# Extra matrix products in the waits of a decoder layer's feed-forward and cross attention (Trainium2, one core)

## The chip, the cores and the metric

The kernel runs on one core of one Trainium2 chip. The metric is the device time of one execution in microseconds (us); lower is better. The core has five engines that run at the same time and wait for one another by semaphores: TensorE (PE, matrix products; its weight loads are shown apart as PEld), VectorE (DVE), ScalarE (ACT), GpSimd (POOL) and SyncE (SP, which here issues most loads). TensorE writes to PSUM, eight banks of 512 f32 values per partition. TensorE's clock is 2.4 GHz at its full level and 1.2 GHz at the lower one; the profile gives it as the granted share of full speed (1.00 or 0.50).

## The reference

One decoder layer on x of 8 items x 128 tokens x 256 features, with a context of the same shape. Cut to its order of work:

```python
x = x + attn(layernorm(x))              # gated delta rule over 128 tokens, 16 heads,
                                        # then a feed-forward of width 1024:
#   x1 = xin + o @ wo
#   h2 = rmsnorm(x1, ln2_w)
#   attn = x1 + (silu(h2 @ w_gate) * (h2 @ w_up)) @ w_down
x = x + xattn(layernorm(x), ctx, ctx)   # 8 heads: softmax(q^T k / sqrt(d)) v, features on the rows
x = x + ffn(layernorm(x))               # 64 experts, the best 4 per token, and a shared expert
```

## The kernel before

The kernel is written engine by engine, in blocks. A block (`nc.Block()`) holds one instruction list per engine; within a list the order is fixed by hand, and all engines leave a block together, through a barrier at its end. The blocks are, in order: preparation, the delta rule (`build_delta`, most of the time), feed-forward (`build_mlp`), cross attention (`build_cross`) and the experts (`build_experts`).

**Feed-forward, `build_mlp`.** TensorE finishes the output projection (line 1218: 16 products of 128x256 onto sums begun earlier). VectorE adds x (L1252), ScalarE squares and sums (L1272), GpSimd makes the inverse root (L1290, L1292), VectorE scales (L1255), in two halves of four items each (`HB` is 4). TensorE transposes the result (L1225), waiting for each item (`h2_made`); ScalarE copies it out with the weights of `ln2` (L1277), which it first waits for (`x_in`). Then come eight chunks of gate and up products, each 128x128 by 128x512 in f32 (L1236), ScalarE's silu (L1283) and VectorE's product (L1259), and at the end the down products (L1242) with VectorE's additions (L1263).

**Cross attention, `build_cross`.** GpSimd first clears a few tiles (L1389 to L1396, nine increments of `fixed_made`), VectorE takes the statistics of the layer norm (L1300, L1303), and SyncE loads the context and then the first seven groups of expert weights. For each item b, TensorE makes `scores` in four steps u (L1428; products of 32 rows), VectorE the negated maxima (L1535), TensorE transposes these (`maxima_T`, L1437), VectorE puts them into the queries (L1543). Then TensorE makes the scores once more, transposed (`scores_T`, L1455, four steps), ScalarE the exponentials (L1513), TensorE `values` (L1467; products of 32 columns), and VectorE divides and adds (L1547 to L1551). `ctx_T` (L1445) transposes the context. The list on TensorE is software-pipelined: before the loop it handles item 0's `ctx_T`, its four `scores` and its `maxima_T`; in the loop it interleaves item b's `scores_T` and `values` with item b+1's `scores`. In the last item (`more` is false) nothing stands in their place.

**Experts, `build_experts`.** Statistics (L1300 again, L1303), normalising (L1876), transposes (L1699), routing, then 16 groups of four experts. This block is not touched.

A product of f32 operands shows as two records of TensorE in the trace (L1236: 64 products, 128 records).

Of the kernel before, what the change touches and what calls it, by code (L numbers as in the profile page):

```python
# [19 lines left out]
P = 128  # L20
# [5 lines left out]
HALF = TOK // 2  # L26
# [89 lines left out]
class Room:  # L116
# [5 lines left out]
    def take(self, *shape):  # L122
        n = 1
        for s in shape:
            n *= s
        v = self.arena[:, self.at:self.at + n]
        self.at += n
        assert self.at <= self.arena.shape[1], self.at
        if len(shape) == 2:
            v = v.rearrange("p (a b) -> p a b", b=shape[1])  # L130
        elif len(shape) == 3:
            v = v.rearrange("p (a b c) -> p a b c", b=shape[1], c=shape[2])
        elif len(shape) == 4:
            v = v.rearrange("p (a b c d) -> p a b c d", b=shape[1], c=shape[2], d=shape[3])
        return v


def halves(v):
# [1024 lines left out]
def build_mlp(nc, a, fixed, room, ps, wo, wo_in):  # L1163

    consts, x0, o_all, x1 = fixed["consts"], fixed["x0"], fixed["o_all"], fixed["x1"]
# [12 lines left out]
    HB = B // 2  # L1178
# [3 lines left out]
    with ExitStack() as ctx:  # L1182
# [10 lines left out]
        @block.sync  # L1193
        def _(sp):
            sp.dma_start(w_gate, a["w_gate"].rearrange("(k p) n -> p k n", p=P)).then_inc(w_in, 16)
            sp.dma_start(w_up, a["w_up"].rearrange("(k p) n -> p k n", p=P)).then_inc(w_in, 16)
            sp.dma_start(w_down, a["w_down"].rearrange("(c p) n -> p c n", p=P)).then_inc(w_in, 16)
            sp.dma_start(xr, a["x"].rearrange("b t d -> t b d")).then_inc(x_in, 16)
            with nc.allow_non_contiguous_dma(reason="256 single weights, feature on partition"):
                for k in range(KD):  # L1200
                    sp.dma_start(ln2[:, k:k + 1], a["ln2_w"].rearrange("(k p o) -> k p o", p=P, o=1)[k]).then_inc(x_in, 16)

        def tok_cols(b):
            return ps[:, b * D:(b + 1) * D]
# [9 lines left out]
        @block.tensor  # L1214
        def _(pe):
            for b in range(B):
                for h in range(PROJ, H):
                    last = nc.tensor.matmul(tok_cols(b), o_all[:, h, b * P:(b + 1) * P], wo[:, h, :],
                                            start=False, stop=(h == H - 1 and b % 2 == 1))
                if b % 2:  # L1220
                    last.then_inc(oproj_done, 1)
            for b in range(B):
                pe.wait_ge(h2_made, b + 1)
                for k in range(KD):
                    last = nc.tensor.transpose(hps[:, k, b * P:(b + 1) * P], h2[:, b, k * P:(k + 1) * P], ident)  # L1225
                if b % HB == HB - 1:
                    last.then_inc(h2T_done, 1)
            pe.wait_ge(w_in, 48)
            for c in range(NI):
                if c >= 2:  # L1230
                    pe.wait_ge(m_made, c - 1)
                for w, dst, done in ((w_gate, gate_ps(c), gate_done), (w_up, up_ps(c), up_done)):
                    for n in range(2):
                        pe.wait_ge(h2T_made, KD * (n + 1))
                        for k in range(KD):
                            last = nc.tensor.matmul(dst[:, n * HALF:(n + 1) * HALF], w[:, k, c * P:(c + 1) * P],  # L1236
                                                    h2T[:, k, n * HALF:(n + 1) * HALF], start=(k == 0), stop=(k == KD - 1))
                    last.then_inc(done, 1)
            pe.wait_ge(m_made, NI)
            for b in range(B):  # L1240
                for c in range(NI):
                    last = nc.tensor.matmul(tok_cols(b), mT[:, c, b * P:(b + 1) * P], w_down[:, c, :],  # L1242
                                            start=(c == 0), stop=(c == NI - 1))
                if b % 2:
                    last.then_inc(down_done, 1)

        @block.vector
        def _(dve):
# [75 lines left out]
def build_cross(nc, a, fixed, room, ps, ring, ring_in):  # L1324
# [6 lines left out]
    consts, x1, mhalf = fixed["consts"], fixed["x1"], fixed["mhalf"]  # L1331
# [19 lines left out]
    def bank(i):  # L1351
        return ps[:, i * HALF:(i + 1) * HALF]
# [5 lines left out]
    val = bank(7)  # L1358

    with ExitStack() as ctx:  # L1360
# [56 lines left out]
        @block.tensor  # L1417
        def _(pe):
            def scores(b, u):

                qh, cp = u // 2, u % 2
                pe.wait_ge(y_made, 2 * b + 2)
                pe.wait_ge(ctx_in(b), 16)
                need(pe, max_made, 4 * b + u - 1)
                for slot, par in ((0, 1), (1, 0)):
                    for i in range(2):
                        r = slice((2 * cp + i) * C, (2 * cp + i + 1) * C)
                        last = nc.tensor.matmul(bank(2 * (u % 2) + i)[:, slot * D:(slot + 1) * D], yq[par][b % 2][r, qh * P:(qh + 1) * P],  # L1428
                                                cb[r, b, :], start=True, stop=True, tile_position=((2 * cp + i) * C, 0))
                last.then_inc(s_done, 1)  # L1430

            def maxima_T(b):
                need(pe, vT_made, 2 * b + 2)
                need(pe, qa_made, 2 * b)
                for qh in range(2):
                    pe.wait_ge(max_made, 4 * b + 2 * qh + 2)
                    last = nc.tensor.transpose(mT_ps[:, qh * P:(qh + 1) * P], nm[:, qh, :], ident)  # L1437
                last.then_inc(mT_done, 1)

            def ctx_T(b):  # L1440
                pe.wait_ge(ctx_in(b), 16)
                need(pe, qa_made, 2 * b)
                need(pe, vT_made, 2 * b)
                for l in range(2):
                    last = nc.tensor.transpose(cT_ps[:, l * P:(l + 1) * P], cb[:, b, l * P:(l + 1) * P], ident)  # L1445
                last.then_inc(cT_done, 1)

            def scores_T(b, par, cp):
                pe.wait_ge(qa_made, 2 * b + par + 1)
                pe.wait_ge(ca_made, 2 * b + par + 1)  # L1450
                need(pe, exp_made, 4 * b + 2 * par + cp)
                for l in range(2):
                    for i in range(2):
                        r = slice((2 * cp + i) * C, (2 * cp + i + 1) * C)
                        last = nc.tensor.matmul(bank(4 + i)[:, l * D:(l + 1) * D], ca[par][b % 2][r, l * P:(l + 1) * P], qa[par][r, :],  # L1455
                                                start=True, stop=True, tile_position=((2 * cp + i) * C, 0))
                last.then_inc(sT_done, 1)

            def values(b, par, part):

                pe.wait_ge(exp_made, 4 * b + 2 * par + 2)
                pe.wait_ge(vT_made, 2 * b + 2)
                need(pe, x2_made, b)
                for l in range(2):
                    for c in range(NC):
                        lhs = ones[par] if part else vT[par][b % 2][:, l, c * C:(c + 1) * C]
                        last = nc.tensor.matmul(val[c * C:(c + 1) * C, part * D:(part + 1) * D], lhs, pT[par][:, c, l, :],  # L1467
                                                start=(part == 0 and par == 0 and l == 0), stop=(part == 1 and par == 1 and l == 1),
                                                tile_position=(0, c * C))
                if part:  # L1470
                    last.then_inc(val_done if par else half_done, 1)

            pe.wait_ge(fixed_made, 9)
            ctx_T(0)
            for u in range(4):
                scores(0, u)
            maxima_T(0)
            for b in range(B):
                more = b + 1 < B
                scores_T(b, 0, 0)  # L1480
                if more:
                    scores(b + 1, 0)
                scores_T(b, 0, 1)
                if more:
                    scores(b + 1, 1)
                    ctx_T(b + 1)
                scores_T(b, 1, 0)
                if more:
                    scores(b + 1, 2)
                values(b, 0, 0)  # L1490
                values(b, 0, 1)
                scores_T(b, 1, 1)
                if more:
                    scores(b + 1, 3)
                values(b, 1, 0)
                if more:
                    maxima_T(b + 1)
                values(b, 1, 1)

        @block.scalar  # L1500
        def _(act):
# [561 lines left out]
```

## Time and profile before

| what | value |
|---|---|
| runs, device time | 1109.33 us median of 3 (1108.75 to 1110.88) |
| the profiled execution, device time | 1104.52 us |
| its span, from the first instruction to the last | 1102.7 us |
| mean granted TensorE clock | 0.955 |
| TensorE busy | 969.9 us, 88% of the span |
| VectorE, ScalarE, GpSimd busy | 656.0, 500.7, 440.6 us |
| feed-forward block | 720.1 to 823.8 us |
| cross attention block | 823.8 to 956.5 us |
| expert block | 956.5 us to the end |

The engines' busy times are shares of the whole span and overlap. Busy is not the same as fast: at the lower clock a product takes twice as long and is busy all that time. Times in the rows below count from the span's start.

### The profile page before, as it was taken

To read this page: it belongs to the slowest core of one execution; us is meant where nothing else is said; L and a number is where in the kernel's file an instruction comes from. 1 tells how busy PE (TensorE), PEld (TensorE's weight loads), DVE (VectorE), ACT (ScalarE), POOL (GpSimd) and SP (SyncE) were. 2 spreads that over 40 slices of the span, in tenths; PEclk is the share of its full clock that TensorE was granted. 3 is DMA by queue.
4 is the path that set the end of the run, shared out by engine and by line. 5 is a ranking of instruction groups with operands and counts; after the bars stand their busy time and mean duration, and the time that the engine had idled before them with its cause. 6 is when DMAs were issued, how large, how long until landed. Compare 5 with 4: busy or idle time off the path is not lost. (4 is left out here: it accounts for less than half of the span.)

```text
span 1102.7 us, 26101 instructions
## 1 busy us (share of the span) xinstructions
PE 969.9 (88%) x10729; PEld 656.9 (60%) x10745; DVE 656.0 (59%) x1072; ACT 500.7 (45%) x1354; POOL 440.6 (40%) x517
## 2 busy tenths in 40 slices
PE   3767999999999999999999789979987999599987
PEld 1444567656765676567656658854474666356654
DVE  3146877897789778977897752011123666464442
ACT  1256667767676767666767640021101333222221
POOL 1344567566756675667566522020004221014000
PEclk9788999999999999999999999989995999799998
DMA  2000000000000000000000010040009920119993
GB/s 73 22 11 11 16 18 10 14 16 18 9 15 17 18 9 15 15 19 9 14 16 10 4 63 18 1 153 0 1 12 294 266 69 1 34 58 277 266 252 106
DMA packets 53046, 62.01 MB, mean 56 GB/s; under 512 B 5120, under 2 KB 45504, under 8 KB 52928
## 3 DMA queue, kind: packets, MB, share of 16 engines
q1 hardware_dynamic: 51072, 56.67, 19.0%
q0 software_dynamic: 768, 2.62, 0.8%
q8 instruction: 86, 1.41, 0.5%
q10 hardware_dynamic: 1088, 1.05, 0.3%
q14 instruction: 32, 0.26, 0.1%
HBM read 57.97 MB, written 2.36 MB: 55 GB/s over the span
## 5 line engine op out<-in xcount | busy, mean ns | idle before, releaser
L497 PE MATMUL psum<-arena 128*128 128x128 f32 (+2 forms) x2048 | 218.6, 255 | 13.4 <-DVE arena L961 7.7
L497 PEld LDWEIGHTS psum<-arena 128*128 128x128 f32 (+2 forms) x2048 | 194.0, 159 | 53.5 <-issue 32.6
L491 PE MATMUL psum<-arena 128*128 128x512 f32 x384 | 184.1, 610 | 13.2 <-POOL arena L1070 8.2
L916 DVE SCALAR_TENSOR_TENSOR arena<-psum,arena 128x1016 f32<-128x1016 f32 x144 | 180.3, 1252 | 13.6 <-ACT arena L848 12.3
L1078 POOL TENSOR_TENSOR arena<-arena 128x512 f32<-128x512 f32 x64 | 81.2, 1270 | 167.2 <-ACT arena L810 88.8
L491 PEld LDWEIGHTS psum<-arena 128*128 128x128 f32 x384 | 68.2, 194 | 74.9 <-issue 65.9
L1113 POOL TENSOR_TENSOR arena<-arena 128x1024 bf16<-128x1024 f32 x48 | 89.5, 1893 | 1.3
L818 ACT ACTIVATE arena<-psum 128x128 f32<-128x128 f32 x256 | 66.7, 274 | 26.4 <-PE psum L587 25.9
L510 PEld LDWEIGHTS psum<-arena 32*32 32x32 f16 x4096 | 35.0, 89 | 68.2 <-issue 61.2
L1513 ACT ACTIVATE arena<-psum 128x1024 f32<-128x1024 f32 x32 | 32.8, 1026 | 82.7 <-PE psum L1455 82.7
L965 DVE TENSOR_TENSOR arena<-arena,psum 128x512 f32<-128x512 f32 x64 | 43.3, 676 | 42.7 <-PE psum L497 42.7
L1535 DVE TENSOR_REDUCE arena<-psum 128x4 f32<-128x1024 f32 x32 | 39.0, 1224 | 46.0 <-PE psum L1428 46.0
L510 PE MATMUL psum<-arena 32*32 32x32 f16 x4096 | 47.4, 173 | 21.4 <-DVE arena L934 17.8
L1236 PE MATMUL psum<-arena 128*128 128x512 f32 x128 | 57.4, 612 | 3.5 <-ACT arena L1277 3.5
L502 PE MATMUL psum<-arena 128*128 128x128 f32 x384 | 57.4, 290 | 1.2 <-POOL arena L1125 1.1
L1141 POOL TENSOR_TENSOR arena<-arena 128x1024 f32<-128x1024 f32 x16 | 37.7, 2356 | 45.8 <-ACT arena L894 45.8
L818 ACT ACTIVATION_READ_ACCUMULATOR arena<-psum 128x1 f32 x256 | 52.9, 207 | 0.2
L961 DVE TENSOR_TENSOR arena<-arena,psum 128x512 bf16<-128x512 f32 x64 | 43.5, 681 | 15.4 <-PE psum L497 15.4
L502 PEld LDWEIGHTS psum<-arena 128*128 128x128 f32 x384 | 45.2, 147 | 10.2 <-issue 6.8
L1790 PE MATMUL psum<-arena 128*128 128x256 bf16 x384 | 48.5, 278 | 2.6 <-DVE arena L1963 2.6
L663 PE MATMUL psum<-arena 128*128 128x256 f32 x224 | 50.4, 380 | 0.0
L587 PE MATMUL psum<-arena 128*128 128x128 f32 x256 | 43.0, 293 | 8.2 <-ACT arena L853 4.7
(227 smaller groups left out, 1719.6 us busy)
## 6 DMA issues: line engine op xcount, KB each, us to landing
arena<-in_e_gate SPq DMA_DIRECT2D x16, 768.0 KB, 16.0
arena<-in_e_up SPq DMA_DIRECT2D x16, 768.0 KB, 17.8
arena<-in_e_down SPq DMA_DIRECT2D x16, 768.0 KB, 18.4
arena<-in_x SPq DMA_DIRECT2D x2, 1024.0 KB, 8.8
arena<-in_wk SPq DMA_DIRECT2D x16, 128.0 KB, 2.2
arena<-in_wq SPq DMA_DIRECT2D x16, 128.0 KB, 2.2
arena<-in_wv SPq DMA_DIRECT2D x16, 128.0 KB, 2.2
arena<-in_wo SPq DMA_DIRECT2D x4, 512.0 KB, 5.6
```

What stands on the lines that cost most here:

```text
L491: last = nc.tensor.matmul(cols(dst, n), w[:, k, :], hT[:, k, n * HALF:(n + 1) * HALF], start=(k == 0), stop=(k == KD - 1))
L497: last = nc.tensor.matmul(dst[:, b, :], lhs(b), rhs(b), start=True, stop=True)
L502: last = nc.tensor.transpose(dst[:, b, :], src(b), ident)
L510: last = nc.tensor.matmul(dst[s, b, :], lhs[s, b, :], rhs[s, b, :], start=True, stop=True, tile_position=(q * QB, q * QB))
L663: nc.tensor.matmul(tok_cols(b), o_all[:, head, b * P:(b + 1) * P], wo[:, head, :], start=(head == 0 and b % 2 == 0), stop=False)
L818: last = nc.scalar.activation(scrap[:, n * HB + b, :], turned[:, b, :], ACT.Square, accum_out=sums[:, n * HB + b:n * HB + b + 1])
L916: nc.vector.scalar_tensor_tensor(conv[:, :, shift:], src[:, :, :P - shift], taps[:, 3 - shift:4 - shift], conv[:, :, shift:], ALU.mult, AL ...
L961: nc.vector.tensor_tensor(bank(r16, n), bank(rest, n), bank(pd, n), ALU.subtract).then_inc(r_made[n], 1)
L1078: nc.gpsimd.tensor_tensor(bank(rest, n), bank(vp[other], n), bank(u, n), ALU.subtract).then_inc(rest_made[n], 1)
L1113: nc.gpsimd.tensor_tensor(gm16[i], over_b(incl, P), gpart[:, i, 0:B].unsqueeze(2).broadcast_to([P, B, P]), ALU.mult).then_inc(gm_made, 1)
L1236: last = nc.tensor.matmul(dst[:, n * HALF:(n + 1) * HALF], w[:, k, c * P:(c + 1) * P], h2T[:, k, n * HALF:(n + 1) * HALF], start=(k == 0), ...
L1790: last = nc.tensor.matmul(acc[:, b, :], back[g % 2][:, b * P:(b + 1) * P], yp[g % 2][:, p, :], start=False, stop=(g == NG - 1 and p == PAR ...
```

## The change

A helper `keep_busy` issues products of two constant tiles that nobody reads, into PSUM banks that nobody needs at that moment. They carry no semaphore; TensorE executes them in its order like any other product. There are 48 of them: in feed-forward 2 before each half of the transposes, 4 after them and 4 after the last down product; in cross attention 6 before and 6 after the first `ctx_T`, 2 after each of item 0's four `scores`, 2 after its `maxima_T`, 2 after three of the four `scores_T` of the last item, and 8 after the last `values`.

```diff
+def keep_busy(nc, fixed, dst, n):
+
+    consts = fixed["consts"]
+    for _ in range(n):
+        nc.tensor.matmul(dst, consts[:, 0:P], consts[:, 0:HALF], start=True, stop=True)
+
...
             for b in range(B):
+                if b % HB == 0:
+                    keep_busy(nc, fixed, ps[:, 5 * HALF:6 * HALF], 2)
                 pe.wait_ge(h2_made, b + 1)
                 for k in range(KD):
                     last = nc.tensor.transpose(hps[:, k, b * P:(b + 1) * P], h2[:, b, k * P:(k + 1) * P], ident)
                 if b % HB == HB - 1:
                     last.then_inc(h2T_done, 1)
+            keep_busy(nc, fixed, ps[:, 3 * HALF:4 * HALF], 4)
             pe.wait_ge(w_in, 48)
...
                 if b % 2:
                     last.then_inc(down_done, 1)
+            keep_busy(nc, fixed, ps[:, 7 * HALF:8 * HALF], 4)
...
             pe.wait_ge(fixed_made, 9)
+            keep_busy(nc, fixed, val, 6)
             ctx_T(0)
+            keep_busy(nc, fixed, val, 6)
             for u in range(4):
                 scores(0, u)
+                keep_busy(nc, fixed, val, 2)
             maxima_T(0)
+            keep_busy(nc, fixed, val, 2)
             for b in range(B):
                 more = b + 1 < B
                 scores_T(b, 0, 0)
                 if more:
                     scores(b + 1, 0)
+                else:
+                    keep_busy(nc, fixed, bank(0), 2)
                 scores_T(b, 0, 1)
                 if more:
                     scores(b + 1, 1)
                     ctx_T(b + 1)
+                else:
+                    keep_busy(nc, fixed, bank(0), 2)
                 scores_T(b, 1, 0)
...
                 scores_T(b, 1, 1)
                 if more:
                     scores(b + 1, 3)
+                else:
+                    keep_busy(nc, fixed, bank(0), 2)
                 values(b, 1, 0)
                 if more:
                     maxima_T(b + 1)
                 values(b, 1, 1)
+            keep_busy(nc, fixed, bank(0), 8)
```

## Rows read from the trace of the kernel before

**Rows 1.** Page, granted TensorE clock in 40 slices of the span, in tenths.
```profile
PEclk9788999999999999999999999989995999799998
```

**Rows 2.** The chain that ended last, its first work: start, us, engine, line.
```profile
956.55 2.71 DVE arena L1300 x8
```

**Rows 3.** Timeline around two barriers: start, us, engine, line; idle before, releaser.
```profile
707.15 12.25 PE L663 MATMUL psum<-arena 128*128 128x256 f32 x56
720.11 0.37 SPq L1195 DMA_DIRECT2D arena<-in_w_gate  x1
...
821.84 1.03 PE L1242 MATMUL psum<-arena 128*128 128x256 f32 x4
822.90 0.69 DVE L1263 TENSOR_TENSOR arena<-arena,psum 128x512 f32<-128x512 f32 x1 [6.22 <-PE psum L1242]
823.85 0.31 POOL L1389 MEMSET arena<- 128x256 f32 x1 [84.53 <-POOLq L1182]
```

**Rows 4.** Line 1236, 742 to 790 us: durations, first and last start.
```profile
L1236 PE MATMUL psum<-arena x114: 592/592/593, 741.5 to 790.0; 128*128 128x512 f32 x114
```

**Rows 5.** Timeline of feed-forward's start, TensorE and ScalarE.
```profile
720.14 7.14 PE L1218 MATMUL psum<-arena 128*128 128x256 f32 x32 [0.74 <-PEq L109]
728.40 1.23 PE L1225 MATMUL psum<-arena 128*128 128x128 f32 x8 [1.11 <-DVE arena L1255]
730.72 1.97 PE L1225 MATMUL psum<-arena 128*128 128x128 f32 x8 [1.09 <-DVE arena L1255]
734.77 2.42 ACT L1277 ACTIVATE arena<-psum,arena 128x512 f32<-128x512 f32 x4 [5.88 <-DMA arena<-in_ln_w]
736.18 57.40 PE L1236 MATMUL psum<-arena 128*128 128x512 f32 x128 [3.49 <-ACT arena L1277]
```

**Rows 6.** Busy us by stretch: PE, PEld, DVE, ACT, POOL; granted clock; DMA share, GB/s.
```profile
736.00:739.00 3.00, 2.82 (x4) 1.30 (x5) 0.00 (x0) 1.19 (x3) 3.00 (x1) 0.50 0.02 5
739.00:742.00 3.00, 3.00 (x7) 1.25 (x6) 0.00 (x0) 0.00 (x0) 0.32 (x1) 0.72 0.00 0
```

**Rows 7.** Expert stage's transposes: a row of the timeline, two of the stretches.
```profile
962.40 3.67 PE L1699 MATMUL psum<-arena 128*128 128x128 f32 x16 [3.27 <-DVE arena L1876]
...
962.40:965.90 3.50, 3.50 (x17) 3.46 (x18) 2.21 (x7) 1.79 (x3) 0.00 (x0) 0.50 0.09 32
965.90:969.40 3.50, 3.50 (x33) 3.50 (x33) 0.00 (x0) 0.60 (x1) 0.00 (x0) 0.99 0.80 272
```

**Rows 8.** Timeline of cross attention before its loop.
```profile
825.35 0.16 POOL L1396 MEMSET arena<- 128x16 f32 x2
841.65 2.08 PE L1455 MATMUL psum<-arena 32*128 32x256 f32 x8 [0.58 <-DVE arena L1543]
```

**Rows 9.** Timeline of TensorE in the loop's second item, cut at 875 us.
```profile
861.26 1.13 PE L1455 MATMUL psum<-arena 32*128 32x256 f32 x8
...
866.89 1.06 PE L1428 MATMUL psum<-arena 32*128 32x256 f32 x8
867.88 1.94 PE L1467 MATMUL psum<-arena 128*32 128x256 f32 x32
...
874.38 0.92 PE L1455 MATMUL psum<-arena 32*128 32x256 f32 x6
```

**Rows 10.** Stretches of the loop's first item.
```profile
853.00:856.00 3.00, 3.00 (x33) 1.38 (x32) 1.23 (x1) 0.00 (x0) 0.00 (x0) 0.50 1.06 254
856.00:859.00 3.00, 2.73 (x28) 1.60 (x24) 0.33 (x1) 1.02 (x1) 1.05 (x2) 0.88 1.07 332
```

**Rows 11.** Timeline of the loop's last item and the barrier behind it.
```profile
939.98 1.13 PE L1455 MATMUL psum<-arena 32*128 32x256 f32 x8
951.49 1.94 PE L1467 MATMUL psum<-arena 128*32 128x256 f32 x32 [1.12 <-ACT arena L1513]
955.81 0.42 DVE L1551 TENSOR_TENSOR arena<-arena 128x256 f32<-128x256 f32 x1
956.50 0.48 SPq L1661 DMA_DIRECT2D arena<-in_w_router  x1
```

## The prediction

> **What bounds the kernel now.** I read the profile from the outside in. First the granted TensorE clock over forty slices of 27.6 us [rows 1]: it is at full speed nearly everywhere, and the two stages that the change touches (the feed-forward block, 720 to 823 us, and cross attention, 824 to 956 us) have one bad slice, the 31st, 827 to 855 us, at 5 tenths. There TensorE runs at 1.2 GHz instead of 2.4. So the prize is small and its place is known. Then the chain that ended last [rows 2]: it can be followed back to 956.55 us, the start of the expert stage, and no further, because there every engine leaves a common barrier. What the change does before 956.5 us thus reaches the end only as a shift of that barrier, and the 146 us behind it are untouched. I therefore read the two barriers next [rows 3]. At 823.85 us GpSimd starts the first operation of cross attention after 84.53 us of idleness and is released from the barrier; TensorE's last product had ended at 821.84 + 1.03 = 822.87 and VectorE's last addition at 822.90 + 0.69 = 823.59. At the barrier before, TensorE's products end at 707.15 + 12.25 = 719.40 and the next stage's first load is issued at 720.11: that load waits for nothing but the barrier. So a stage ends when its slowest engine is done, TensorE included, and products that nobody reads count there like any others.
>
> **The price of one filler.** A filler is a 128x128 by 128x512 product in f32. The feed-forward products have the same shape: at full clock 114 records start in 790.0 - 741.5 = 48.5 us, 0.429 us apart [rows 4], and a product is two records, so a filler takes 0.86 us. At half the clock it takes twice that, 1.7 us. There are 12 in feed-forward and 36 in cross attention, 41 us of TensorE; only what falls into waits is free. TensorE executes in order, so whatever stands behind a filler waits for it; the change adds no semaphore.
>
> **Feed-forward, start.** The projection ends at 720.14 + 7.14 = 727.28 [rows 5]. Then come two fillers (1.72), four tokens' transposes (1.23), two fillers (1.72), the other transposes (1.23 at full clock; now 1.97), four fillers (3.43): 9.33 us, to 736.61. The first feed-forward product started at 736.18, so it comes 0.43 us later. Later transposes cost nothing of their own: ScalarE, who copies them, waits for a load until 734.77 anyway. In return the clock holds. Today it is 0.50 in 736 to 739 and 0.72 on average in 739 to 742 [rows 6], so it rose at about 742 - 3 x 0.22 / 0.50 = 740.7: 4.5 us of products at half speed, 2.25 us lost. Net **-1.8 us**; bounds -2.25 (fillers wholly hidden) and about +3 (the last fillers at half clock).
>
> For that the transposes must not count as idleness. In the expert stage 16 transposes from 962.40 are all that TensorE does until 965.9, at clock 0.50, and right after them it is 0.99 [rows 7]: transposes raise the clock, so they hold it too. The Trainium skill, "TensorE: Matmul & The Clock Gate", section "Part 4: PE-mode transpose", says the reverse, that transposes do not count as TensorE being busy and leave the full clock unengaged; by that page the last four fillers would run at half clock, an estimate of 3.4 us more, and the sum below would be 8.9 instead of 5.5. The trace disagrees, and I go by it.
>
> **Feed-forward, end.** Four fillers run from 822.87 to 826.30 at a clock that is full there. The barrier waited for VectorE until 823.59, so all engines start cross attention 826.30 - 823.59 = **+2.7 us** late. Bounds: 0, if a barrier did not wait for products, which rows 3 speak against, and 6.1 at half clock.
>
> **Cross attention, before the loop.** TensorE is released when GpSimd's memsets end, 825.35 + 0.16 = 825.51 [rows 8]. Today it then waits for the context load, for y and for VectorE's four maxima, and enters the loop at 841.65. After the change the same road holds 22 fillers (6 + 6 + 4 x 2 + 2): 18.9 us, four scores steps at 0.99 (866.89 to 867.88, [rows 9]) and two pairs of transposes at some 0.4: 18.9 + 4.0 + 0.8 = 23.7, so the loop starts at 849.2. TensorE has become the bound of this stretch: with all its waits it takes 16.1 us today, and the fillers alone take 18.9; behind them queue the scores, the maxima, the queries and the exponentials. **+7.5 us**. Bounds: +3, if records overlap better than I add them, and +10, if the first of the fillers still run at half clock (feed-forward's start lost 2.25 us that way).
>
> **The loop.** The first item runs from 841.65 to 861.26, 19.61 us; the second, whose clock is full, from 861.26 to 874.38, 13.12 us [rows 9]. The clock rose in the first one: 0.50 in 853 to 856, 0.88 in 856 to 859, so at about 856.7 [rows 10]. With a warm start the first item should take 13.12: **-6.5 us**, at least if the clock, full when it begins, holds as in the items behind it. Bounds: 0 and -6.5. Items 2 to 7 have no fillers and change nothing.
>
> **The last item and the end.** After three of its four score steps two fillers stand where the next item's scores would. From 939.98 [rows 11]: 0.99 + 1.72, again 0.99 + 1.72, 0.99, values 1.94, 0.99 + 1.72, values 1.94, together 13.0, to 952.98. Today it is 951.49 + 1.94 = 953.43. So 0.45 us are won. But then eight fillers, 6.87 us, run to 959.85, while VectorE's last addition, 955.81 + 0.42 = 956.23, is what the barrier waits for now: the expert stage starts 959.85 - 956.23 = **+3.6 us** late. They buy nothing there: after the barrier TensorE still waits some 6 us for stats and a load before its first transposes (956.5 to 962.4), and goes cold again. Bounds: 0 and about +8.
>
> **The sum.** -1.8 + 2.7 + 7.5 - 6.5 + 3.6 = +5.5 us. The loads of expert weights that cross attention issues start 2.7 us later and are needed only in the expert stage, which is later too. The profiled execution took 1104.52 us, the median of the runs is 1109.33, 4.8 us more. Against its own time the sum gives 1110.0; on the median, 1109.33 + 5.5 = **1114.8 us**.
>
> **Rivals.**
> *The clock's rise is a matter of luck today.* In the profile it came in the first run of value products (853.0 to 856.6). If in the timed runs it comes one run later, part of the 4.8 us by which they exceed the profile is this, and the change gives it back, since its fillers raise the clock for certain. For it: TensorE had by then run the loop for 11 us, from 841.65, without a rise. Against: three runs within 2.1 us. Time: down to 1114.8 - 4.8 = 1110.0.
> *Faster, by the same mechanism gone further.* 6.5 us are lost in 856.7 - 841.65 = 15.1 us of cold loop, 0.43 us for each. It decides when the usual cold stretch is over (5.5 + 2.2) / 0.43 = 18 us longer than the profiled one, that is, a whole cold item more; with 23 us more (two runs of value products missed on top) the time is 1114.8 - 9.9 = 1104.9. Against it: the median would then stand 9.9 us over the profile, not 4.8.
> *Fillers at half clock.* If the clock falls in the barrier and the wait for memsets (some 2 us) or in feed-forward's start, some of them double: 2 to 4.5 us, 1117 to 1119.
> *The barrier does not wait for fillers.* Then 2.7 and 3.6 fall away: 1108.5, no change.
> *The fillers do not hold the clock.* Both gains go: 5.5 + 2.25 + 6.5 = 14.2, 1123.5.
>
> **How the numbers follow.** Chances: the sum as it stands 0.55 (its own range 1112.5 to 1117), luck partly given back 0.15, faster 0.09, half clock 0.13 (0.02 of it by the page's rule on transposes), hidden at the barriers 0.04, clock not held 0.04. The range 1109 to 1119 leaves out the faster case, the last two and the top of half clock, two in ten. About 0.2%, 2.2 us, is what a measurement of this kernel can tell from no change: faster 0.09; same 0.19 (luck 0.13, barriers 0.04, low edge of the sum 0.02); slower 0.72.
>
> **What would show it.** Right: the first feed-forward product at about 736.6 and records 0.43 us apart from the start; GpSimd's memsets at 826.5 less the 1.8 won before; the loop entered some 23.7 us after the memsets end; a first item of about 13 us at clock 1.00; VectorE's first statistics of the expert stage at about 962. Wrong: memsets unmoved while fillers run (the barrier does not wait), a clock of 0.50 among the fillers, a first item near 19 us, or runs whose median moves less than the profile.

## The result and the profile after

The change makes the kernel slower: 1114.22 us, the median of 20 runs, against 1108.13 us for 20 runs of the kernel before. The ratio is 1.006 with a 95% interval of 1.004 to 1.0081, that is 4.4 to 9.0 us. Ratios here and below are estimated from all executions of both kernels but three that lie more than 1.5% above the fastest of their kernel (one of only_ends, two of fit_no_last), so they are not quite the quotients of the medians. The profiled execution took 1111.20 us with a span of 1109.3 us (before 1104.52 and 1102.7). TensorE's mean granted clock rose from 0.955 to 0.978, and the time rose with it.

The page of the kernel after, TensorE's row and the granted clock in 40 slices of the span:

```profile
PE 996.5 (90%) x10825; PEld 666.7 (60%) x10841; DVE 655.8 (59%) x1072; ACT 501.2 (45%) x1354; POOL 441.1 (40%) x517
...
PEclk9788999999999999999999999999999999899998
```

The bad slice of [rows 1] is gone: the 31st holds a 9. A busy and fast TensorE is what the change set out to get, and it got it. What it paid stands in the timeline. From the kernel after, start, us, engine, line, operation, count, idle time before and what ended it (the row at 735.02 is cut at 760 us):

```profile
718.88 0.37 SPq L1202 DMA_DIRECT2D arena<-in_w_gate  x1
725.90 1.88 PE L142 MATMUL psum<-arena 128*128 128x512 f32 x4
727.61 1.04 PE L1234 MATMUL psum<-arena 128*128 128x128 f32 x8
728.49 1.88 PE L142 MATMUL psum<-arena 128*128 128x512 f32 x4
731.08 3.60 PE L142 MATMUL psum<-arena 128*128 128x512 f32 x8
735.02 25.56 PE L1246 MATMUL psum<-arena 128*128 128x512 f32 x59 [0.34 <-ACT arena L1288]
...
819.31 3.60 PE L142 MATMUL psum<-arena 128*128 128x512 f32 x8
819.51 0.69 DVE L1274 TENSOR_TENSOR arena<-arena,psum 128x512 f32<-128x512 f32 x1 [6.22 <-PE psum L1252]
823.16 0.31 POOL L1400 MEMSET arena<- 128x256 f32 x1 [85.00 <-POOLq L1189]
824.65 0.16 POOL L1407 MEMSET arena<- 128x16 f32 x2
...
835.59 1.13 PE L1439 MATMUL psum<-arena 32*128 32x256 f32 x8
836.65 1.98 PE L142 MATMUL psum<-arena 128*128 128x512 f32 x4
838.56 1.13 PE L1439 MATMUL psum<-arena 32*128 32x256 f32 x8
...
849.43 1.13 PE L1466 MATMUL psum<-arena 32*128 32x256 f32 x8
862.55 1.13 PE L1466 MATMUL psum<-arena 32*128 32x256 f32 x8
941.25 1.13 PE L1466 MATMUL psum<-arena 32*128 32x256 f32 x8
953.11 1.94 PE L1478 MATMUL psum<-arena 128*32 128x256 f32 x32
954.98 7.13 PE L142 MATMUL psum<-arena 128*128 128x512 f32 x16
957.43 0.42 DVE L1573 TENSOR_TENSOR arena<-arena 128x256 f32<-128x256 f32 x1
962.35 0.48 SPq L1683 DMA_DIRECT2D arena<-in_w_router  x1
```

Line 142 is the filler. Read the two barriers first. At the end of feed-forward VectorE's last addition is done at 819.51 + 0.69 = 820.20, but GpSimd is released only at 823.16, behind the fillers that end at 819.31 + 3.60 = 822.91. At the end of cross attention VectorE is done at 957.85, the fillers at 962.11, and the next stage's first load goes out at 962.35. In [rows 3] and [rows 11] the barrier followed VectorE's last addition by 0.26 and 0.27 us.

The block starts 1.23 us earlier than before (718.88 against 720.11), ahead of anything that was changed, so from here on each stretch is measured from its own first row. "ff block" runs from feed-forward's first load to the first memset of cross attention, "way" from the end of the memsets to the loop's first product (line 1466), "loop" to the end of its last values, "end" from there to the expert stage's first load, "two blocks" from the first load of feed-forward to that of the expert stage (1.66 us of memsets included), and "experts" is the rest of the span. All in us, from one profiled execution each:

| kernel | ff block | way | loop | end | two blocks | experts |
|---|---|---|---|---|---|---|
| before | 103.74 | 16.14 | 111.78 | 3.07 | 236.39 | 146.20 |
| after | 104.28 | 24.62 | 105.62 | 7.30 | 243.47 | 146.95 |
| difference | +0.54 | +8.48 | -6.16 | +4.23 | +7.08 | +0.75 |

With -1.23 ahead of the block the span is 6.6 us longer; the medians differ by 6.1.

### The profile page after: what moved, and what is told of

Its sections match the earlier page's. It is cut to its first block and busy times, and to the rows that moved or that the text cites. A ratio compares the mean times of both kernels' runs of the same rounds, so it can differ in the third digit from the quotient of the medians.

```text
span 1109.3 us, 26292 instructions
## 1 busy us (share of the span) xinstructions
PE 996.5 (90%) x10825; PEld 666.7 (60%) x10841; DVE 655.8 (59%) x1072; ACT 501.2 (45%) x1354; POOL 441.1 (40%) x517
## 5 line engine op out<-in xcount | busy, mean ns | idle before, releaser
L498 PE MATMUL psum<-arena 128*128 128x512 f32 x384 | 183.7, 609 | 13.2 <-POOL arena L1077 8.2
L1246 PE MATMUL psum<-arena 128*128 128x512 f32 x128 | 55.2, 593 | 0.3 <-ACT arena L1288 0.3
```

Source lines behind the costliest of these rows:

```text
L498: last = nc.tensor.matmul(cols(dst, n), w[:, k, :], hT[:, k, n * HALF:(n + 1) * HALF], start=(k == 0), stop=(k == KD - 1))
```

## The experiments

Every filler writes a PSUM bank that nobody needs at that moment, so each kernel below computes all that the reference asks for. The runs of one kernel scatter by up to about 17 us, so each ratio carries its interval, and the stage table tells what the median alone can't. Runs are medians in us, each beside the kernel before on its own chip.

| kernel | ff block | way | loop | end | two blocks | experts | runs / before | ratio (95%) |
|---|---|---|---|---|---|---|---|---|
| no_end_fillers | 101.65 | 24.61 | 105.63 | 3.07 | 236.62 | 151.68 | 1110.11 / 1107.70 | 1.0015 (0.999 to 1.004) |
| only_ends | 106.37 | 16.15 | 112.14 | 7.31 | 243.63 | 161.0 | 1116.76 / 1107.70 | 1.0083 (1.0056 to 1.011) |
| only_ff_start | 101.55 | 16.15 | 112.78 | 3.07 | 235.20 | 148.96 | 1106.42 / 1107.70 | 0.9992 (0.997 to 1.0015) |
| only_cross_front | 103.68 | 26.32 | 105.27 | 3.07 | 239.99 | 147.16 | 1113.97 / 1107.70 | 1.0054 (1.0028 to 1.0081) |
| fit | 101.61 | 14.11 | 112.77 | 3.08 | 233.23 | 147.70 | 1102.95 / 1105.80 | 0.9969 (0.9939 to 0.9998) |
| fit_no_last | 101.60 | 14.11 | 105.28 | 3.07 | 225.71 | 148.71 | 1104.96 / 1105.80 | 0.9975 (0.9945 to 1.0006) |
| none_between | 104.24 | 18.06 | 112.57 | 7.30 | 243.83 | 150.03 | 1117.46 / 1105.80 | 1.0125 (1.0088 to 1.0162) |
| ff_transposes | 102.12 | 16.15 | 112.44 | 3.07 | 235.43 | 154.17 | 1110.52, one run | none |
| fit_ones | 101.73 | 16.91 | 103.65 | 3.08 | 227.03 | 153.67 | 1102.31 / 1106.83 | 0.9969 (0.9951 to 0.9987) |
| fit_twos | 101.79 | 20.82 | 103.66 | 3.07 | 230.99 | 152.36 | 1104.96 / 1106.83 | 0.9987 (0.9966 to 1.0008) |
| fit_head | 101.74 | 16.92 | 103.64 | 3.07 | 227.03 | 147.54 | 1097.99 / 1106.55 | 0.9928 (0.9902 to 0.9953) |

**no_end_fillers: the change without the fillers ahead of the two barriers.**

```diff
-            keep_busy(nc, fixed, ps[:, 7 * HALF:8 * HALF], 4)
-            keep_busy(nc, fixed, bank(0), 8)
```

> The changed kernel without the 4 fillers after the down products and without the 8 after the last values; the other 36 stay. Theory (a stage ends when TensorE's last product ends, fillers included): cross attention starts 2.7 us earlier after the end of feed-forward's last addition than in the changed kernel, the expert stage some 4.3 us earlier, so the time falls by about 7 us against the changed kernel, to about the kernel before (-1 to +1 us). Rival (the barrier does not wait for products): no difference to the changed kernel. Rival (the end fillers carry a warm clock over the barrier): without them the fillers after GpSimd's memsets start at half clock and the way into the loop is 2 to 4 us longer, so that only 3 to 5 us are won.

The timeline at the barrier behind feed-forward:

```profile
821.30 0.69 DVE L1273 TENSOR_TENSOR arena<-arena,psum 128x512 f32<-128x512 f32 x1 [6.22 <-PE psum L1252]
822.25 0.31 POOL L1399 MEMSET arena<- 128x256 f32 x1 [82.30 <-POOLq L1189]
```

VectorE's addition ends at 821.99 and GpSimd starts 0.26 us later, as before. The block is 2.63 us shorter than after the change and the end 4.23 us shorter; the two together, 6.86 us, are what the barriers charged. The way and the loop are those of the kernel after to 0.01 us. The runs are 4.1 us below those of the change. By the two ratios it is 5.0 us, give or take some 3.6 from their intervals, so the runs alone neither show nor exclude 6.9; the stages show it. In this profile the expert stage is 4.7 us longer than in the kernel after; where, the waits say. From the table of waits, TensorE's row for the expert stage's gate and up products (total us, count, longest), without the end fillers, and then the same row of the kernel after:

```profile
PE psum L1779 <- issue: 10.1, 4, 4.4
```
```profile
PE psum L1781 <- issue: 5.4, 1, 5.4
```

In the kernel before this row sums to 4.4 us. The trace names no releaser ("issue"). By the engine's list these products wait for their tokens and for expert weights, and the DMA engines are busy all the time around the longest of these waits (share 1.06 from 1070 to 1080 us without the end fillers), so weights that come late are the likely cause, argued and not shown. How much waiting there is differs from one profile to the next, 4 to 10 us among these three.

**only_ends: only those two.**

```diff
+            keep_busy(nc, fixed, ps[:, 7 * HALF:8 * HALF], 4)
+            keep_busy(nc, fixed, bank(0), 8)
```

> The kernel before with nothing but the 12 fillers at the two block ends (4 after the down products, 8 after the last values). Theory: pure loss, 2.7 us at the first barrier and 6.9 - 2.8 = 4.1 us at the second (more if the last fillers run at half clock), +6.8 us against the kernel before, and the clock in cross attention's first item is 0.50 as before, because nothing follows the four fillers. Rival (the barrier does not wait): no change. Rival (a warm end carries over): the first item becomes shorter than 19 us and part of the loss comes back.

The timeline at feed-forward's end:

```profile
822.78 3.60 PE L142 MATMUL psum<-arena 128*128 128x512 f32 x8
822.98 0.69 DVE L1271 TENSOR_TENSOR arena<-arena,psum 128x512 f32<-128x512 f32 x1 [6.22 <-PE psum L1249]
826.63 0.31 POOL L1397 MEMSET arena<- 128x256 f32 x1 [87.18 <-POOLq L1189]
```

Again 826.63 - 823.67 = 2.96 us from VectorE's end to the memset, 2.70 more than the usual 0.26, and 7.31 us at the other end. The fillers buy nothing: the way (16.15) and the loop (112.14) are those of before. So the charge is wholly theirs, 6.9 us, and the runs show 9.1 (6.2 to 12.2 by the interval). The expert stage of this one profile, 161.0 us, is far longer than any other's; it is not used.

**only_ff_start: only the fillers around the first transposes.**

```diff
+                if b % HB == 0:
+                    keep_busy(nc, fixed, ps[:, 5 * HALF:6 * HALF], 2)
+            keep_busy(nc, fixed, ps[:, 3 * HALF:4 * HALF], 4)
```

> The kernel before with nothing but the 8 fillers at feed-forward's start (2 before each half of the transposes, 4 after). Theory: the clock stays at 1.00 and the block from its first load to its last addition is 2.2 us shorter; the time falls by 2.2 us (-0.2%), at the edge of what the runs can tell. Rival (the page's rule that transposes count as idle): the last four fillers at half clock, the block 1 us longer or the same.

Busy us in two stretches around the first feed-forward products (columns as in [rows 6]):

```profile
731.00:735.00 4.00, 4.00 (x17) 2.08 (x15) 0.00 (x0) 0.76 (x2) 0.72 (x1) 1.00 0.42 118
735.00:739.00 4.00, 3.70 (x9) 1.63 (x9) 0.00 (x0) 1.66 (x3) 3.80 (x1) 1.00 0.00 0
```

The clock stays at 1.00, where [rows 6] has 0.50 and 0.72, and the block is 2.19 us shorter. The median of the runs is 1.3 us lower, not to be told from none. The gain is real in the stage and too small for the runs.

**only_cross_front: only the fillers ahead of the loop (6, 6, four times 2, 2).**

> The kernel before with nothing but the 22 fillers ahead of cross attention's loop. Theory: the loop is entered 8.5 us later than before (24.6 us after the memsets instead of 16.1), the first item falls from 19.6 to 13.1 us, together +2 us against the kernel before; up to 4 us more if without the fillers at the end of feed-forward the first of the 22 run at half clock. Rival (the fillers fit into waits): the loop is entered at the same time, -6.5 us in all. Rival (luck: in the usual run of the kernel before the clock rises later than in the profiled one): 0 to -3 us.

The timeline of the first six fillers and of the loop's entry, then two stretches:

```profile
824.94 7.11 PE L142 MATMUL psum<-arena 128*128 128x512 f32 x12 [2.70 <-POOL arena L1403]
...
851.20 1.13 PE L1462 MATMUL psum<-arena 32*128 32x256 f32 x8
```
```profile
826.00:829.00 3.00, 3.00 (x5) 1.13 (x4) 0.52 (x8) 0.00 (x0) 2.19 (x4) 0.54 0.81 250
829.00:832.00 3.00, 3.00 (x10) 1.28 (x8) 0.00 (x0) 0.00 (x0) 2.89 (x4) 1.00 1.06 380
```

Six fillers take 7.11 us here and 5.42 after the change, because some of them run at half clock. The way is 26.32 us, 1.7 more. It would be easy to say that the four fillers ahead of the barrier prevent this, since TensorE idles 2.70 us here and 1.97 in the kernel after. But no_end_fillers hasn't got those four either, and it has the same idle time. Its row, and below it that of the kernel after:

```profile
823.96 5.42 PE L142 MATMUL psum<-arena 128*128 128x512 f32 x12 [2.70 <-POOL arena L1406]
```
```profile
824.87 5.42 PE L142 MATMUL psum<-arena 128*128 128x512 f32 x12 [1.97 <-POOL arena L1407]
```

There the clock held, and its way is 24.61 us, that of the kernel after. So the barrier's fillers bought nothing in that profile, and whether the half clock here is chance or goes back to the missing fillers of feed-forward's start no run tells. The front by itself loses 10.18 - 6.51 = 3.7 us, and without the fillers at half clock it would still lose 2: a warm loop doesn't pay for 22 fillers.

**none_between: the change without the fillers between the scores steps and before the loop.**

```diff
-                keep_busy(nc, fixed, val, 2)
...
-            keep_busy(nc, fixed, val, 2)
```

> The changed kernel without the 2 fillers after each of item 0's scores steps and the 2 after its maxima's transposes (10 fewer). Theory (these hold up the scores, because the maxima they are to fill are shorter): the way into the loop falls from 24.6 to about 19 us, the first item stays at 13.1 us, so about -5.7 us against the changed kernel, near the kernel before +1. Rival (they are needed to hold the clock into the loop): the way into the loop shortens, but the first item goes back towards 19 us.

The loop's first row, then two stretches around it:

```profile
842.50 2.08 PE L1466 MATMUL psum<-arena 32*128 32x256 f32 x8 [0.58 <-DVE arena L1563]
```
```profile
840.00:843.00 3.00, 1.36 (x6) 0.82 (x6) 2.27 (x4) 0.00 (x0) 0.06 (x1) 0.74 1.07 228
843.00:846.00 3.00, 3.00 (x18) 2.27 (x16) 0.00 (x0) 1.03 (x1) 2.36 (x2) 0.50 1.05 331
```

My own expectation failed and the rival held. The way shrinks to 18.06 us, but ahead of the loop TensorE is busy 1.36 us of 3.00, the clock falls there, and the first scores take 2.08 us instead of 1.13. The loop is the cold one, 112.57, and the runs are the slowest of all. Twelve fillers early didn't carry the clock over the waits that follow them.

**fit: each place gets what its wait holds; none after the maxima, none at the end.**

```diff
-            keep_busy(nc, fixed, ps[:, 7 * HALF:8 * HALF], 4)
+            keep_busy(nc, fixed, ps[:, 7 * HALF:8 * HALF], 1)
-            keep_busy(nc, fixed, val, 6)
+            keep_busy(nc, fixed, val, 2)
-            keep_busy(nc, fixed, val, 6)
+            keep_busy(nc, fixed, val, 4)
-                keep_busy(nc, fixed, val, 2)
+                keep_busy(nc, fixed, val, (0, 1, 0, 1)[u])
-            keep_busy(nc, fixed, val, 2)
-                    keep_busy(nc, fixed, bank(0), 2)     # three places
+                    keep_busy(nc, fixed, bank(0), 1)     # three places
-            keep_busy(nc, fixed, bank(0), 8)
```

> Fillers cut to what the waits hold: feed-forward's start as in the change (2, 2, 4), 1 after the down products, 2 before the first context transposes and 4 after them, 1 after the second and 1 after the fourth scores step, none after the maxima's transposes, 1 instead of 2 at the three places of the last item, none at the end. Theory (the loss is only fillers that outlast their wait; the gain is the warm clock): feed-forward 2.0 us shorter than before, way into the loop 15 to 16 us instead of 16.1, loop without its cold part, 104 to 105.5 us instead of 111.8, end as before; together -9 to -10.5 us against the kernel before, 0.991 of its time. Rival (it takes the change's number of fillers to hold the clock): the clock falls on the way into the loop, the first item stays near 19 us, and the whole is -2 to -4 us.

**fit_no_last: the same without the three fillers in the last item.**

> As the kernel with fitted fillers, but without any in the last item. Theory: the clock falls in the last item as in the kernel before, and its value products take 3.4 instead of 1.9 us: 1.0 to 1.5 us more than with one filler at each place. Rival (fillers there cost as much as they give): no difference.

Stretches at the loop's entry, of fit and then of fit_no_last, and one in the last item of the latter:

```profile
837.00:840.00 3.00, 2.27 (x14) 1.33 (x14) 1.77 (x3) 0.00 (x0) 0.71 (x1) 1.00 1.06 374
840.00:843.00 3.00, 2.65 (x16) 2.02 (x16) 1.23 (x1) 1.03 (x1) 1.71 (x2) 0.65 1.08 255
843.00:846.00 3.00, 3.00 (x14) 1.85 (x12) 0.98 (x1) 1.39 (x3) 0.00 (x0) 0.50 1.05 303
```
```profile
837.00:840.00 3.00, 2.41 (x20) 1.89 (x22) 1.29 (x3) 1.03 (x1) 2.32 (x2) 1.00 1.07 324
840.00:843.00 3.00, 3.00 (x28) 2.48 (x26) 1.74 (x2) 1.48 (x3) 0.10 (x1) 1.00 1.06 255
...
936.00:939.00 3.00, 3.00 (x30) 1.42 (x24) 0.00 (x0) 0.05 (x1) 0.00 (x0) 0.65 0.00 0
```

The first and the last products of fit's last item:

```profile
939.81 1.13 PE L1466 MATMUL psum<-arena 32*128 32x256 f32 x8
949.68 1.94 PE L1478 MATMUL psum<-arena 128*32 128x256 f32 x32
```

The ways are equal to the hundredth (14.11 us, 2 less than before: the first transposes and scores now run warm), and up to the loop the two programs are the same. Yet in one profile the clock falls in the first scores and the loop takes 112.77 us, and in the other it holds, 105.28. The 12 runs of fit fall into two groups with nothing between, 1096.78 to 1098.23 (five) and 1102.25 to 1109.54 (seven). Their mean granted clocks go with the groups: 0.973 in four of the five (0.968 in the other) and 0.963 to 0.968 in the seven. With this few fillers the clock holds in some executions and falls in others, so fit missed its expectation, and the two medians can't be compared for the last item. The last items can: in fit's own profile, at full clock, it takes 11.81 us, against 13.44 in fit_no_last, 13.45 before and 13.80 after the change. One filler in each place shortens the item by 1.6 us, two lengthen it by 0.35.

**fit_ones and fit_twos: fit, with one (two) fillers behind every scores step and one (two) behind the maxima.**

```diff
-                keep_busy(nc, fixed, val, (0, 1, 0, 1)[u])
+                keep_busy(nc, fixed, val, 1)      # fit_twos: 2
+            keep_busy(nc, fixed, val, 1)          # fit_twos: 2
```

> The kernel with fitted fillers, but with 1 filler after every one of item 0's scores steps (there: after the second and fourth) and 1 after its maxima's transposes. In the two profiles of that front the clock fell once at the loop's entry (first items cold, 112.8 us for the loop) and held once (105.3 us), and the timed runs fell into two groups. Theory (whether the clock holds there hangs on how much full-array work lies in the last microseconds before the loop, so three more fillers make it certain): way into the loop 16 to 17 us, loop 104 us in every execution, runs without a slow group, -8 to -10 us against the kernel before (0.991 to 0.993). Rival (still too few): the clock falls at the entry, the loop takes 111 us or more and the gain is -1 to -3 us.

> As the kernel with one filler at each of the five places, with two, as in the change. Theory: the clock holds, as in the three profiles that had this middle part; the way into the loop is 20 to 21.5 us, the loop 104 us, together -4 to -5.5 us against the kernel before (0.995 to 0.996) and 4 to 5 us behind the version with single fillers, if that holds the clock. Rival (the fillers before the first scores are needed too): the clock falls at the entry, +2 to +4 us against the kernel before.

The loop is now 103.65 us in both: warm, and with the shorter last item. One filler a step costs 2.8 us of the way against fit, two cost 6.7, and the second buys nothing more. Why one filler a step was enough here is not shown. The blocks are 9.36 and 5.40 us shorter than before; the runs give back only 4.5 and 1.9. In the profiles the rest went in the expert stage. The timeline of its transposes and router products in fit_ones, and a stretch of it:

```profile
952.73 3.68 PE L1720 MATMUL psum<-arena 128*128 128x128 f32 x16 [1.86 <-DVE arena L1897]
956.19 6.93 PE L1728 MATMUL psum<-arena 128*128 128x64 f32 x32
```
```profile
957.00:960.00 3.00, 3.00 (x16) 3.00 (x15) 0.00 (x0) 0.04 (x1) 0.00 (x0) 0.50 0.65 223
```

Those 32 products took 3.73 us before; here the clock is at 0.50 and they take 6.93. The stage's head, up to the transposes of the gathered tokens, takes 39.0 us against 35.64. In the kernel before the clock rose as the 16 transposes ended ([rows 7]); here, after the same 16, it rose only at about 965.6, and in fit_twos alike.

**fit_head: fit_ones, with seven more fillers that are to carry the clock into the expert stage, sized to its waits.**

```diff
+            keep_busy(nc, fixed, bank(0), 2)      # cross attention's end
...
+            keep_busy(nc, fixed, bank(7), 2)      # experts: before the wait for the router's weights
...
+            keep_busy(nc, fixed, bank(7), 3)      # experts: behind their transposes
```

> The kernel with single fillers (1 at each of the five places before the loop), and 2 more at the end of cross attention (1.7 us, under the 2.8 us of VectorE's last division), 2 at the start of the expert stage (before the router's weights arrive) and 3 after their transposes. In the kernels with one and with two fillers at those places the expert stage took 39.0 and 39.9 us to its first gathered tokens instead of 35.6, at clock 0.50 until 960 us. Theory (that stage lost there what the clock had won in cross attention): 35 to 36 us to the first gathered tokens in every execution, feed-forward and cross attention as with single fillers (101.7 and 125.3 us), the time 1 to 4 us below that version's, about -6 to -9 us against the kernel before (0.992 to 0.995). Rival (the expert stage ends when its loads of weights do, so a faster head only lengthens the waits for them): no difference to the version with single fillers (0.997).

Its timeline at cross attention's end and in the head of the expert stage, and the same stretch as above:

```profile
943.71 1.98 PE L142 MATMUL psum<-arena 128*128 128x512 f32 x4
946.91 1.96 PE L142 MATMUL psum<-arena 128*128 128x512 f32 x4 [1.22 <-PEq L1371]
950.45 2.84 PE L142 MATMUL psum<-arena 128*128 128x512 f32 x6
955.30 3.68 PE L1731 MATMUL psum<-arena 128*128 128x64 f32 x32
```
```profile
957.00:960.00 3.00, 3.00 (x21) 2.34 (x21) 0.98 (x8) 0.00 (x0) 0.00 (x0) 1.00 0.67 228
```

The router products are back at 3.68 us, the head takes 34.7, and the two fillers at cross attention's end leave the end at 3.07: 2 x 0.86 = 1.7 us fit into the 2.80 us that VectorE needs after the last values. The last three outlast their wait a little: the transposes behind them start 6.26 us into the stage, against 5.90 in fit_ones. Which of the three places is needed no run tells. It is the best version: 1097.99 us, 0.9928 of before (0.9902 to 0.9953), 8.6 us less than before and some 15 less than the change. That is 4.0 us more than fit_ones gave, near the 4.3 won in the head. The five short executions of fit took no longer (1096.78 to 1098.23); but here none of the six is above 1099.93.

**ff_transposes: only_ff_start, with each filler replaced by eight transposes of the same constants.**

```diff
-        nc.tensor.matmul(dst, consts[:, 0:P], consts[:, 0:HALF], start=True, stop=True)
+        for j in range(4):
+            nc.tensor.transpose(dst[:, j * P:(j + 1) * P], consts[:, 0:P], consts[:, 0:P])
+            nc.tensor.transpose(dst[:, j * P:(j + 1) * P], consts[:, 0:P], consts[:, 0:P])
```

> The kernel before with fillers at feed-forward's start alone, and each of them 8 transposes of 128x128 in place of a 128x512 product (a like time: 8 transposes take 0.88 us in the changed kernel). TensorE then does nothing but transposes from the end of the output projection to the first feed-forward product. Theory (transposes count as work, as the expert stage's do): clock 1.00 throughout, first feed-forward products 0.43 us a record, block 2.1 us shorter than before, as with products. Rival (the page's rule that they do not count): the clock falls to 0.50 before the feed-forward products and they start cold, block as before or 1 to 4 us longer.

From 725.92 to 734.82 TensorE does nothing but transposes; then it waits 0.76 us for ScalarE's copy. The first feed-forward products (a row cut at 758.9 us), and two stretches:

```profile
735.58 23.84 PE L1248 MATMUL psum<-arena 128*128 128x512 f32 x55 [0.76 <-ACT arena L1289]
```
```profile
726.00:735.00 9.00, 8.82 (x81) 8.58 (x79) 2.95 (x10) 1.85 (x6) 2.00 (x3) 1.00 0.73 227
735.00:738.00 3.00, 2.42 (x6) 1.25 (x7) 0.00 (x0) 1.59 (x3) 3.00 (x1) 1.00 0.00 0
```

The clock stays at 1.00 through 8.9 us of them and in the products behind, and the block is 1.62 us shorter than before. It falls short of the expected 2.1 because the load that ScalarE waits for came later, 15.27 us into the block instead of 14.66. The Trainium skill, "TensorE: Matmul & The Clock Gate", section "Part 4: PE-mode transpose", says that transposes do not count as TensorE being busy in the same way and that the full clock does not engage for them. The trace of this run, one execution with f32 transposes, disagrees: they held the clock. That transposes also raise it, as I read [rows 7], is not shown: in fit_ones and fit_twos the same 16 did not.

## Why the prediction was right

It said 1114.8 us and +5.5; the runs gave 1114.22 and +6.1 beside a before of 1108.13. The sign, the mechanism and each term's sign held; two terms were too small, mostly by the same omission. That the time came within 0.6 us is partly luck: in the profile the stages lost 7.1 us, not 5.5, and the 20 runs of before lie 1.2 us below the three (1109.33) that the sum was added to. By its own steps:

| step | predicted | measured | how |
|---|---|---|---|
| feed-forward, start | -1.8 | -2.16 | last addition's end in the block: 101.32 against 103.48 |
| feed-forward, end | +2.7 | +2.70 | 823.16 - 820.20 - 0.26 |
| way into the loop | +7.5 | +8.48 | 24.62 against 16.14 |
| first item | -6.5 | -6.49 | 862.55 - 849.43 = 13.12 against 19.61 |
| items 2 to 7 | 0 | -0.02 | 78.70 against 78.72 |
| last item and end | +3.6 | +4.58 | +0.35 and +4.23 |
| sum | +5.5 | +7.09 | 7.08 by the blocks |

**Price of a filler.** Right: eight records take 3.60 us at full clock, 0.86 a filler and 0.17 for the tail of the last record.

**Feed-forward, start.** Slightly better than priced. I charged the transposes 1.23 us for four tokens; in the stream of fillers the next work starts 728.49 - 727.61 = 0.88 us behind them. The fillers end at 734.68, and the first product waits 0.34 us more for ScalarE. So it stands 735.02 - 718.88 = 16.14 us into the block against 16.07 before: 0.07 us lost, not 0.43. That the transposes between the fillers would hold the clock was right, though the row it was read from doesn't carry it (see ff_transposes). The clock in the products is 1.00, as only_ff_start shows apart.

**The barriers wait for fillers.** Right at both places, and shown by taking the fillers away (6.86 us back) and by putting them alone (2.70 and 4.24 us lost, nothing gained). The rival that the barrier doesn't wait falls.

**Way into the loop.** This is the first mis-sized term. I added scores (0.99) and two fillers (1.72) to 2.71 us a step; the rows show 838.56 - 835.59 = 2.97, some 0.27 more for going from the 32-row scores to the 128-row fillers and back. The four steps take 847.40 - 835.59 = 11.81 us instead of 4 x 2.71 = 10.84, and that is the miss of 0.98; the other terms of the stretch (0.3 more for fillers, 0.4 less for transposes) nearly cancel. Whether it is the change of shape or the weight load that goes with it no run tells apart. That TensorE becomes the bound of the stretch is right: with one filler a step instead of two, and six ahead of the steps instead of twelve, the way is 16.91, with two it is 20.82.

**First item.** Right to 0.01 us, and the loop's clock holds. The stretch at its entry:

```profile
849.00:852.00 3.00, 2.65 (x20) 1.70 (x20) 0.53 (x1) 1.03 (x1) 2.22 (x2) 1.00 1.06 234
```

**Last item and end.** The second mis-sized term, 1.0 us too small: three more such turns (0.8 us) change the predicted -0.45 into +0.35, and the eight fillers end 7.06 us after the values, not 6.87. That they buy nothing held: the transposes behind the barrier take 3.58 us, at half clock for the most part, against 3.67 before.

**Luck of the clock's rise.** The rival had it that the 4.8 us by which the runs exceeded the profile lie in the cold loop of before. They do not, as far as profiles tell: all six with a cold entry (before, only_ends, only_ff_start, ff_transposes, fit, none_between) have a loop of 111.78 to 112.78. What does differ is the expert stage, 146.2 to 154.2 without the discarded one, with 4.4 to 10.1 us of waits at its gate and up products in the three profiles looked at above. That the runs scatter for the same reason is argued from this, not shown. The runs' own clocks speak against the rival too: 4.8 us more of loss would be 4.8 / 0.43 = 11 us more at half clock, an estimate of 0.005 off the mean granted clock, but the median of the 35 executions of before beside no_end_fillers has 0.955, as the profiled one. The faster case falls with it. Chance does sit at the loop's entry, but for a version with fewer fillers (fit and fit_no_last), not for before.

**Fillers at half clock.** Not in the change's profile; in only_cross_front the first six took 1.7 us more, in no_end_fillers, with the same 2.70 us of idleness ahead of them, they did not. In none_between and fit the clock fell later, at the loop's entry.

**Left open.** What in one execution makes the clock hold and in another fall, at the loop's entry with the same program up to there, and at the first six fillers behind the same wait; and why the expert stage's first 16 transposes are followed by the full clock in one kernel and by the half clock in another. Of fit_ones' 6.1 us over fit_head in the expert stage the head explains 4.3; for the rest there is only one profile of each.

## What to carry to other kernels

Price a filler at its own duration against the measured wait that it is to fill (0.86 us here), put in what fits, and ahead of a barrier no more than the slowest engine still has to do: the change paid 6.9 us at two barriers and 8.5 in front of a loop for a warm start worth 6.5, and the same idea with sized fillers, carried on into the next stage, was 0.7% faster than before. When a stage gets shorter and the runs don't follow, look at the head of the next one; there the clock had been lost here. A higher mean clock is not a shorter time.

## What the hardware did that I had not expected

- Going from 32-row products to 128-row ones and back cost 0.27 us (2.97 us a step against 2.71 by the rows); among the fillers themselves the rows add up, 0.86 us each.
- In the cold loop TensorE was busy 3.00 us of 3.00 with products and the clock stayed at 0.50: 853 to 856 us in [rows 10], 843 to 846 in none_between and in fit. In the head of fit_ones' expert stage it stayed there from the first transposes at 952.73 to about 965.6.
- The same program up to the loop's entry held the clock in one execution (105.28 us of loop) and lost it in another (112.77).
- Transposes alone held the full clock for 8.9 us, in the one execution of ff_transposes.
